# Group maxima of a two-layer transformer in 64-row tiles, with a searched order of the work

### What is the reference?

```python
scores = einsum('bhqd,bhkd->bhqk', q, k) / sqrt(8)      # 16 heads, 2048 x 2048
attn = softmax(where(causal, scores, -inf), axis=-1)     # exact row maximum is taken out
out = einsum('bhqk,bhkd->bhqd', attn, v)
x = x + ga * out.reshape(t, 128) @ W_o
x = x + gb * ffn(layernorm(x) * (1 + cb) + sb)           # top 2 of 8 experts
```

### What was edited?

- In groups 1 to 3 a maximum tile contracts over 64 rows by 32 columns instead of 128 rows. Eight of the nine products are kept in those 64 rows (low by low is left to the scores, in the other half). Heads 0 and 1 of a group have them in rows 0 to 63, heads 2 and 3 in rows 64 to 127, and tiles of heads j and j + 2 follow each other. Group 0 also contracts over 64 rows, but all its heads lie in rows 0 to 63.
- A group is loaded by 22 transfers, three under way, instead of 8 with two under way (one for group 1); the load of zeros into the shift rows is gone; two of the four heads of the even buffer have rows cleared and ones loaded again once per layer. The shift of a unit in groups 1 to 3 is stored by two transfers instead of one.
- The greedy plan becomes a beam search (60 plans wide) over the same list of work, with two lanes for the 64-row tiles, and .06 us booked for each switch between 64-row and 128-row tiles.

```diff
 def max_tiles(g, Q):
-    return [(g, Q, j, qb, c) for qb in range(TPC) for j in range(GH) for c in range(Q >= 2, Q + 1)]
+    return [(g, Q, j, qb, c) for qb in range(TPC) for i in range(2) for c in range(Q >= 2, Q + 1) for j in (i, i + 2)]
...
+def in_half(g, j):
+    return 0 if g == 0 else j // 2
+def main_rows(g, j):
+    return slice(HALF * in_half(g, j), HALF * in_half(g, j) + HALF)
...
-def schedule():
...
-        if t_max <= t_step + GREED and k < len(base):
...
+LANES = 2
+SWITCH = .06
+BEAM, SAME, SPREAD = 60, 10, 1.
...
+    def whole(self, at, took):
+        self.pe = max(self.pe, at) + SWITCH * self.mode + took
+        self.mode = 0
...
+            lane = self.lane if self.mode else (self.pe + SWITCH,) * 2
...
+def schedule(width=None):
...
-LOADS = 1 + 3 + 3 + 1
+LOADS, WAYS = 22, 3
...
-                        keys = m.KD[p][:, j, :] if kind == "diff" else KS[p][:, j, c * CH:c * CH + w]
+                        rows = main_rows(gg, j)
+                        keys = m.KD[p][rows, j, :] if kind == "diff" else KS[p][rows, j, c * CH:c * CH + w]
                         for z in range(0, P, 32):
-                            mm = pe.matmul(buf[z:z + 32, 0:w], QS[p][:, j, (4 * Q + qb) * P + z:(4 * Q + qb) * P + z + 32],
-                                           keys, start=True, stop=True, tile_position=(0, z), skip_group_check=True)
+                            mm = pe.matmul(buf[z:z + 32, 0:w], QS[p][rows, j, (4 * Q + qb) * P + z:(4 * Q + qb) * P + z + 32],
+                                           keys, start=True, stop=True, tile_position=(rows.start, z), skip_group_check=True)
```

More of the change, by code:

```diff
@@ L38 @@
 NG = H // GH
-SHIFT0 = 96
+HALF = P // 2
 MXBUF = 3
@@ L64 @@
 TURN_LAG = 3
+RELUS = 3
 DIFF_LEAD = 3
-GREED = .2
 CLOCK = 2330.
@@ L69, with last_rows, shift_rows @@
 KD_IN = 22.
+def in_half(g, j):
+    return 0 if g == 0 else j // 2
+def main_rows(g, j):
+    return slice(HALF * in_half(g, j), HALF * in_half(g, j) + HALF)
+def last_rows(half):
+    return slice(HALF, HALF + HD) if half == 0 else slice(0, HD)
+def shift_rows(half):
+    return slice(96, 96 + 2 * GH) if half == 0 else slice(32, 32 + 2 * GH)
 def max_tiles(g, Q):
-    return [(g, Q, j, qb, c) for qb in range(TPC) for j in range(GH) for c in range(Q >= 2, Q + 1)]
+    return [(g, Q, j, qb, c) for qb in range(TPC) for i in range(2) for c in range(Q >= 2, Q + 1) for j in (i, i + 2)]
 def paired(m):
@@ L85, in step_off, with final_tile @@
     return max(0, STEPS[s][2] * P - STEPS[s][1] * CH)
+def final_tile(m):
+    return m[2:] == (GH - 1, TPC - 1, m[1])
 def max_order():
@@ L104, in max_order @@
     return out + [("turn", u) for _, u in due]
-def schedule():
-    base = max_order()
-    pe = dve = act = 0.0
-    out, rot = [], []
[L113 to L131, removed]
-            out.append(("rot", len(rot)))
[L133 to L152, removed]
-        if t_max <= t_step + GREED and k < len(base):
[L154 to L174, removed]
-        else:
[L176 to L199, removed]
@@ new lines, with diagonal, lane_of, __init__ @@
+LANES = 2
+SWITCH = .06
+BEAM, SAME, SPREAD = 60, 10, 1.
+SECOND_IN = 86.
+ACT_EXP, DVE_MAX, RELU_US = .07, .075, .466
+def diagonal(s):
+    return STEPS[s][2] >= TPC * STEPS[s][1]
+def lane_of(x):
+    return in_half(x[0], x[2])
+class Plan:
+    def __init__(self):
+        self.pe = self.dve = self.act = 0.
+        self.lane, self.mode = (0., 0.), 0
+        self.k = self.s = self.half = self.made = 0
+        self.free = (0.,) * MXBUF
+        self.ready, self.relu_done, self.max_done, self.last_max = {}, {}, {}, {}
+        self.exp_done, self.av_end, self.av_free = (0., 0.), {}, {0: 0.}
+        self.loaded, self.norms, self.normed, self.last = {1: SECOND_IN}, (), (0,) * NC4, None
+    def copy(self):
+        n = Plan.__new__(Plan)
+        n.pe, n.dve, n.act, n.lane, n.mode, n.k, n.s, n.half, n.made = (
+            self.pe, self.dve, self.act, self.lane, self.mode, self.k, self.s, self.half, self.made)
+        n.free, n.exp_done, n.norms, n.normed, n.last = self.free, self.exp_done, self.norms, self.normed, self.last
+        n.ready, n.relu_done, n.max_done, n.last_max = dict(self.ready), dict(self.relu_done), dict(self.max_done), dict(self.last_max)
+        n.av_end, n.av_free, n.loaded = dict(self.av_end), dict(self.av_free), dict(self.loaded)
+        return n
+    def whole(self, at, took):
+        self.pe = max(self.pe, at) + SWITCH * self.mode + took
+        self.mode = 0
+    def rotated(self, kind, x, freed):
+        b = self.made % MXBUF
+        self.free = self.free[:b] + (freed,) + self.free[b + 1:]
+        self.made += 1
+        self.last = (self.last, ("rot", kind, x))
+    def next_free(self):
+        return self.free[self.made % MXBUF] + BACK
+    def norm(self):
+        _, kind, x = self.norms[0]
+        self.norms = self.norms[1:]
+        self.whole(max(self.next_free(), self.av_free[x + 1] + BACK if kind == "norm" else 0), .9 if kind == "out" else .45)
+        self.dve = max(self.dve, self.pe + TO) + {"norm": .5, "attT": .6, "out": 2.5}[kind]
+        self.rotated(kind, x, self.dve)
+        if kind == "norm":
+            Q = UNITS[x][1]
+            self.normed = self.normed[:Q] + (self.normed[Q] + 1,) + self.normed[Q + 1:]
+            if self.normed[Q] == NG:
+                self.norms += ((self.dve + 4, "attT", Q),)
+        elif kind == "attT":
+            self.norms += ((self.dve + 4, "out", x),)
+    def maximum(self, kind, x):
+        at = self.next_free()
+        if kind == "turn":
+            self.whole(max(at, self.last_max[x] + BACK), .22)
+            self.dve = max(self.dve, self.pe + TO) + .6
+            self.ready[x] = self.dve + 2.8
+            self.rotated(kind, x, self.dve)
+        else:
+            lane = self.lane if self.mode else (self.pe + SWITCH,) * 2
+            h = lane_of(x)
+            at = max(at, lane[h], self.loaded.get(x[0], 0) if x[0] else CHUNK_IN[x[1]], KD_IN if kind == "diff" and x[0] == 0 else 0)
+            w = CH if kind == "diff" else max_width(x)
+            end = at + w / CLOCK + .012
+            lane = tuple(end if i == h else max(z, at + .03) for i, z in enumerate(lane))
+            self.lane, self.pe, self.mode = lane, max(lane), 1
+            if kind == "diff":
+                n = DIFF_NUMBER[x]
+                self.act = max(self.act, end + TO, self.max_done[n - RELUS] + BACK if n >= RELUS else 0) + RELU_US
+                self.relu_done[n] = self.act
+                self.rotated(kind, x, self.act)
+            else:
+                n = DIFF_NUMBER.get(x)
+                self.dve = max(self.dve, end + TO, self.relu_done.pop(n) + BACK if paired(x) else 0) + DVE_MAX + w * .00104
+                if paired(x):
+                    self.max_done[n] = self.dve
+                    self.max_done.pop(n - RELUS, None)
+                self.rotated(kind, x, self.dve)
+                if final_tile(x):
+                    self.dve += .64
+                    self.last_max[UNITS.index(x[:2])] = self.dve
+        self.k += 1
+    def scores(self):
+        s, half = self.s, self.half
+        w = CH - step_off(s)
+        self.whole(max(self.ready[UNIT[s]], self.exp_done[half] + BACK), 2 * (w / CLOCK + .012) + (.12 if diagonal(s) else 0))
+        self.act = max(self.act, self.pe + TO, self.av_end.get(s - 2, 0) + BACK) + ACT_EXP + 2 * w * .000833
+        self.exp_done = (self.act, self.exp_done[1]) if half == 0 else (self.exp_done[0], self.act)
+        self.last = (self.last, ("scores", s, half))
+        if half:
+            for z in [s - 1] * (s > 0) + [s] * (s == NST - 1):
+                self.last = (self.last, ("av", z))
+                start = max(self.act + BACK if z == s else 0, self.av_free[UNIT[z]] + BACK if STEPS[z][2] == 0 else 0)
+                self.whole(start, 4 * (CH - step_off(z)) / CLOCK + .02)
+                self.av_end[z] = self.pe
+                self.av_end.pop(z - 3, None)
+                if z in LAST:
+                    self.loaded[LAST.index(z) + 2] = self.pe + LOAD_US
+                if z + 1 in FIRST:
+                    self.act = max(self.act, self.pe + TO) + .466
+                    self.av_free[UNIT[z] + 1] = self.act
+                    self.norms += ((self.act + 1.5, "norm", UNIT[z]),)
+            self.s += 1
+        self.half ^= 1
+    def followers(self, base):
+        more_max = self.k < len(base)
+        can_step = self.s < NST and UNIT[self.s] in self.ready
+        if self.norms and (self.norms[0][0] <= self.pe or not more_max and self.s == NST):
+            n = self.copy()
+            n.norm()
+            return [n]
+        out = []
+        if more_max:
+            kind, x = base[self.k]
+            if kind == "turn" or not x[0] or x[0] in self.loaded:
+                n = self.copy()
+                n.maximum(kind, x)
+                out.append(n)
+        if can_step:
+            n = self.copy()
+            n.scores()
```

(146 more changed lines are left out.)

### What does the profiler show before the change?

One profiled execution on the slowest core, in us unless ns is written; L12 is line 12 of the kernel. 1 busy time (PEld: TensorE's weight loads), 2 busy tenths in 40 slices (PEclk: granted clock), 3 DMA queues, 4 the chain that ended last, 5 costly groups with the idle time before them and its releaser, 6 DMA issues. The chain is left out here.

```text
span 1346.2 us, 40041 instructions
## 1 busy us (share of the span) xinstructions
PE 1159.9 (86%) x16626; PEld 587.7 (44%) x16627; DVE 817.2 (61%) x2700; ACT 822.0 (61%) x1185; POOL 253.2 (19%) x267
## 2 busy tenths in 40 slices
PE   6888999999999995478458999999999997878884
PEld 4433334444444534256223434454434443555652
DVE  5876768677778714411456777766868742744444
ACT  4446787898687883122335878898787876422221
POOL 2560000000000000465251000100100000235662
PEclk9678999999999996688677999999999999789997
DMA  4412004112100000211251311500300000101113
GB/s 143 154 42 78 25 16 92 46 36 59 46 4 4 4 3 1 59 44 40 82 159 45 91 49 37 137 3 4 86 4 5 5 4 1 32 15 40 42 43 109
DMA packets 42316, 63.67 MB, mean 47 GB/s; under 512 B 9808, under 2 KB 32624, under 8 KB 41008
## 3 DMA queue, kind: packets, MB, share of 16 engines
q1 hardware_dynamic: 29200, 31.80, 8.1%
q0 software_dynamic: 11936, 27.63, 7.9%
q10 hardware_dynamic: 1008, 1.77, 0.7%
HBM read 45.20 MB, written 14.91 MB: 45 GB/s over the span
## 5 line engine op out<-in xcount | busy, mean ns | idle before, releaser
L1093 ACT ACTIVATE probs_at<-st 128x1024 f32<-128x1024 f32 (+3 forms) x640 | 555.6, 900 | 118.7 <-PE st L1028 62.3
L1028 PE MATMUL st<-qs,ks 128*32 128x512 bf16 (+3 forms) x5120 | 359.7, 352 | 10.6 <-DMA qs<-shrow_at 5.2
L995 PE MATMUL mx<-ks,qs 128*32 128x512 bf16 (+3 forms) x4096 | 317.2, 357 | 25.1 <-DMA ks<-k_parts 6.3
L1046 PE MATMUL av<-probs_at,vs 128*32 128x512 f32 (+3 forms) x2560 | 291.7, 530 | 2.3 <-issue 2.0
L1119 DVE CUSTOM_DVE_ANT_0 junk_at<-mx,maskN 128x384 f32<-128x384 f32 (+3 forms) x512 | 241.6, 485 | 54.8 <-PE mx L995 51.9
L1115 DVE CUSTOM_DVE_ANT_0 relu_at<-mx,relu_at 128x512 f32<-128x512 f32 x256 | 176.9, 691 | 144.5 <-PE mx L995 142.4
L995 PEld LDWEIGHTS mx<-ks,qs 128*32 128x32 bf16 x4096 | 110.1, 97 | 251.0 <-DVE mxp_at L1119 84.3
L1082 ACT ACTIVATE relu_at<-mx 128x512 f32<-128x512 f32 x256 | 154.3, 603 | 53.1 <-PE mx L995 49.8
L1117 DVE TENSOR_REDUCE mxp_at<-mx 128x1 f32<-128x512 f32 x256 | 175.7, 686 | 8.2 <-PE mx L995 8.2
L1028 PEld LDWEIGHTS st<-qs,ks 128*32 128x32 bf16 x5120 | 132.5, 97 | 108.1 <-ACT probs_at L1093 35.2
L1404 POOL DMA_INDIRECT taken<-table,token x71 | 68.4, 963 | 238.8 <-DVE token L1379 209.8
(11 more groups left out here) (288 smaller groups left out, 1183.4 us busy)
## 6 DMA issues: line engine op xcount, KB each, us to landing
ks<-k_parts POOLq DMA_DIRECT2D x18, 384.0 KB, 5.9
qs<-q_parts POOLq DMA_DIRECT2D x18, 384.0 KB, 9.5
weights<-in_w_dram SPq DMA_DIRECT2D x16, 256.0 KB, 4.2
back<-eo SPq DMA_DIRECT2D x8, 512.0 KB, 5.6
kd_at<-kd_parts POOLq DMA_DIRECT2D x8, 288.0 KB, 6.6
table<-rows SPq DMA_DIRECT2D x8, 260.0 KB, 5.1
weights<-in_dw_dram SPq DMA_DIRECT2D x3, 576.0 KB, 4.5
weights<-in_gw_dram SPq DMA_DIRECT2D x3, 528.0 KB, 4.8
```

The lines of the kernel that those rows point to most:

```text
L995: mm = pe.matmul(buf[z:z + 32, 0:w], QS[p][:, j, (4 * Q + qb) * P + z:(4 * Q + qb) * P + z + 32], keys, start=True, stop=True, tile_positi ...
L1028: mm = pe.matmul(st[half][z:z + 32, y, off:CH], KS[p][:, j, kb * P + z:kb * P + z + 32], QS[p][:, j, Q * CH + off:(Q + 1) * CH], start=Tru ...
L1046: mm = pe.matmul(avb[32 * j:32 * j + 32, off:CH], VS[p][:, kb, j, :], probs[:, s % 2, j, off:CH], start=kb == 0, stop=kb == TPC * Q + 3, t ...
L1093: act.activation(probs[:, s % 2, 2 * half:2 * half + 2, off:CH], st[half][:, :, off:CH], ACT.Exp, scale=SCALE).then_inc(exp_done[half], 1)
```

### How long did it take before?

| | before |
|---|---|
| median of 3 | 1312.54 us |
| lowest, highest | 1311.25, 1324.41 us |
| span of the profiled execution | 1346.2 us |
| TensorE matmul (PE) busy | 1159.9 us, 86% |
| VectorE (DVE) busy | 817.2 us, 61% |
| ScalarE (ACT) busy | 822.0 us, 61% |
| GpSimd (POOL) busy | 253.2 us, 19% |

### What was predicted before the run?

The prediction took TensorE to bound the attentions. From 1312.5 us it took 44 us for the tiles (90 saved less 46 for switches) and added 4 us for finer loads: 1272 us, between 1228 and 1318.

### Did it help?

Slower: a run takes 2.2% more time than it did.

| | before | changed |
|---|---|---|
| median, 4 runs each | 1314.8 us | 1343.49 us |
| lowest, highest | 1311.25, 1324.41 | 1334.85, 1348.49 |
| ratio, 95% interval | | 1.0216 (1.0159 to 1.0274) |
| profiled execution: time, span | not on record, 1346.2 us | 1334.85, 1332.8 us |

The kernel became 29 us slower in these runs, about 2%. The two spans point the other way: the traced execution of before was over 30 us longer than the timed ones, and it took 179 and 212 us between and behind the attentions against 162 and 198 in that of the changed kernel, work that the change does not touch. In the trace of before the attentions run from 61 to 511 us and from 690 to 1135 us; the second starts 70 us earlier than the 760 us given above.

The account below looks back on a forecast made before the run.

Parts of the forecast that it names:

- the net of the tiles: Maximum tiles of groups 1 to 3: 90 us saved side by side less 46 us for switches, 44 us less.
- TensorE bounds the attentions: Attentions: TensorE busy 99.5 and 99.3 of 100 us sets the time; what leaves it comes off until ScalarE fills up.
- Two heads in opposite halves run side by side: Groups 1 to 3: if maximum tiles of two heads in opposite row halves truly overlap, half their time goes.
- Half of 179 us is saved, 90: 960 maximum tiles of groups 1 to 3, about 0.19 us each, take 179 us; running side by side saves 90 us.
- A switch costs the 0.06 us that the new plan books: Each switch between row sizes on TensorE taken at 0.06 us, 46 us together.
- 768 switches: Runs of two or three maximum tiles between scores, as three buffers allow: say 384 runs, two switches each.
- The finer loads lose 4 us: Loads in the same stretches, TensorE only 10 us idle at 75 to 150 us: about 4 us lost, later group 1.
- The new order in itself changes nothing: Searched order of the attentions: the prediction's sum, 1312.5 - 44 + 4, has no term for it.
- The other side: 1338 us if each switch drains the array: Strongest opposing case: 768 switches at 0.15 us cost 115 us against 90 saved; chance of slower 0.20.

### Why was the prediction wrong?

The prediction was 1272 us, with 44 us less for the tiles; measured were 1343.49 us against 1314.8. The main cause: switching TensorE between 64-row and 128-row matmuls costs 0.10 us each way, the changed kernel does it some 950 times, and that is more than the columns that running side by side saves. Putting only the row size of 64 into the kernel before took 1400.72 us instead of 1312.01, while putting only the new order into it took 1303.84.

The step that failed is the net of the tiles, 90 us saved less 46 us for the switches. All three of its sizes missed to the same side: the saving by 30 us (60 instead of 90), the price by 31 us (0.10 instead of 0.06 us, 768 times) and the count by 18 us (some 950 switches instead of 768).

- *TensorE bounds the attentions.* Right, in that what was added to TensorE came out as time. But "busy 99 of 100 us" was read as full: a group of four 512-wide matmuls is on record for 0.39 us, and the next group starts 0.216 us after it, so the records of neighbours overlap and hide gaps. In the second attention of the kernel before, the columns of tiles, scores, masks and values at full clock come to about 366 of 444 us (0.216 us a group of 512 columns, two such for values). The busy share can't tell such gaps, or the switches, from work.
- *Two heads in opposite halves run side by side.* Right: the second tile starts 13 ns after the first. The Trainium skill, page "TensorEngine Tiling (Array Packing)", section "Tiling Modes", says that different tiles can execute matmuls in parallel; the trace agrees with those 13 ns.
- *Half of 179 us is saved, 90.* Too large by 30. By the plan's order, running side by side shortens the columns of groups 1 to 3 from about 87 to 57 us per attention, 60 us in all, since single tiles and the third of three in a row have no partner. In the trace, behind group 0, a step from one maximum tile to the next takes 128 ns instead of 227 with the order alone, 57 us over 572 steps.
- *A switch costs the 0.06 us that the new plan books.* Too small. It is 0.10 us in and 0.10 out (scores to maximum tile 320 ns against 216 without a change, maximum tile to scores 325 against 226). The Trainium skill, same page and section, says in one sentence: "Changing tiling mode (not just tile) drains the TensorE". The trace agrees in so far as every change costs 0.10 us; it does not show what TensorE does in that time. The price stood in the code of the change and had no row behind it; the only row, a record 0.18 us longer than its occupation, allowed anything up to that. Even at 0.06 us there was little to gain: some 950 switches at that price are 57 us, against 60 saved. The plan's own sum says the same, 441.5 us per attention at 0.06 against 442.8 for the plan before (arithmetic of the code, no measurement), and it could be read before the kernel was run.
- *768 switches.* Too few by 180: the number for groups 1 to 3 was right (193 runs of maximum tiles per attention), but group 0 was left out, which changes row size in 45 runs per attention and has nothing to run beside. Those 180 cost little in the end: with group 0 on 72 rows, where no switch shows, the kernel took 1335.54 us, 8 us less with overlapping intervals, and the stretches of group 0 in the trace are 6 us shorter.
- *The finer loads lose 4 us.* Not seen as a loss: in the two attentions TensorE waited for transfers for 8.6 us in the changed kernel and for 12.7 us with the order alone, most of it for keys at the start of the second attention (7.8 and 6.4 us), where the first group is loaded. The finer transfers were not taken out by themselves.
- *The new order in itself changes nothing.* The sum has no term for it; put alone into the kernel before, it saved 8 us (1303.84 against 1312.01).
- *The other side: 1338 us if each switch drains the array.* A price of the switch above the saving is what happened, at 0.10 us instead of 0.15, with more switches and a smaller saving; whether the array drains is not shown. The 1338 us lie near the measured 1343 in part by luck, as too high a price met too large a saving and too small a count.

With the measured sizes the sum is -60 for the columns, +95 for the switches and -8 for the order alone: 27 us slower, against 29 measured. The match is closer than the parts deserve, since some switches lie in waits and the lower clock has a small part. TensorE spent 68 us of the attentions at its lower level against 44 with the order alone, but all of that lies in the stretches of group 0. Behind them, at the full clock in both kernels, the changed one is 23 us longer.

### What carries over to other kernels?

Before small matmuls are put side by side in halves of the rows, count the runs between changes of row size: a pair saves one tile's columns once, and each run pays the switch twice. In an interleaved schedule with runs of two or three tiles, as here, the switch takes it all back. Longer runs with more buffers, or the same row size for the neighbours too, would avoid switches; neither was tried, and somewhat longer runs with the same three buffers were slower (1370.95 us). A constant that a planner books is an assumption to look for in the trace, not a measurement. And a planner's own sum, here a gain of 1.3 us per attention, is worth reading before a larger gain is forecast.

### What did the runs show of the hardware?

- Changing between 64 and 128 rows costs 0.10 us on TensorE in each direction at the full clock, also where the tiles before and after use no common data (values to maximum tile 532 ns, against 429).
- A tile of 72 rows is not a change: eight matmuls of scores are followed by such a tile after 0.43 us, and the last four of them after 216 ns, as among 128-row work.
- Four matmuls of 64 by 32 in one half and four in the other overlap almost completely: they start 13 ns apart, and each group is on record for 0.40 us.
- A 64-row tile behind a 64-row tile in the same half takes 216 to 226 ns, as a 128-row tile does.
- The time at TensorE's lower clock level moved with the order and the tiles, by enough to matter: 44 us of both attentions with the order alone, 66 before, 68 with the change, 106 with 64 rows alone, 119 with the switch booked at 0.101 us. It is not most where the switches are most (428 per attention in the last, 534 in the one before it); the cause was not tried.
